# Logits of the second attention layer: one product per head over 48 stacked rows, with keys and queries moved through DRAM

**Profile.** One profiled execution on the slowest core, in us unless ns is written; L12 is line 12 of the kernel. 1 busy time (PEld: TensorE's weight loads), 2 busy tenths in 40 slices (PEclk: granted clock), 3 DMA queues, 4 the chain that ended last, 5 costly groups with the idle time before them and its releaser, 6 DMA issues.

```text
span 580.2 us, 14052 instructions
## 1 busy us (share of the span) xinstructions
PE 526.4 (91%) x4608; PEld 390.3 (67%) x4609; DVE 377.4 (65%) x1247; ACT 336.2 (58%) x1019; POOL 240.4 (41%) x252
## 2 busy tenths in 40 slices
PE   6679999999898999999989788999999999889996
PEld 4567777777565676667766565777777777656774
DVE  0456677765366894445534777888888887648753
ACT  2466787865250653333322397888888888747330
POOL 4164566645002464697518874463552030012000
PEclk9789999999798999999999999999999999898999
DMA  7346100000391125122111110111110000000002
GB/s 227 101 129 228 50 25 24 23 24 24 108 407 57 46 85 206 64 72 73 45 44 48 29 38 18 34 42 29 29 46 17 12 16 21 2 25 1 7 28 60
DMA packets 25346, 37.20 MB, mean 64 GB/s; under 512 B 8654, under 2 KB 19638, under 8 KB 24446
## 3 DMA queue, kind: packets, MB, share of 16 engines
q1 hardware_dynamic: 19580, 21.36, 12.0%
q0 software_dynamic: 2880, 6.82, 4.2%
q10 hardware_dynamic: 2836, 8.37, 4.0%
HBM read 26.19 MB, written 6.36 MB: 56 GB/s over the span
## 4 chain that ended last, share of the span: by engine, by line
PE 58%; DVE 13%; ACT 8%; issue 7%; DMA 7%; SPq 4%; DVEq 0%; ACTq 0%
PE pair L803 6%; PE pair L966 5%; PE pair L686 5%; PE bank L813 4%; PE bank L703 4%; ACT eup L1287 3%; DMA tiles<-in_edn 3%; PE bank L633 3%; DMA h<-in_txt 3%; PE bank L539 2%; DVE eup L1736 2%; PE pair L865 2%; PE pair L843 2%; PE pair L514 2%; PE bank L933 2%
## 5 line engine op out<-in xcount | busy, mean ns | idle before, releaser
L1287 ACT ACTIVATE eup<-eup,mn 82x164 f32<-82x164 f32 x256 | 107.8, 423 | 32.4 <-DVE mn L1736 32.1
L1736 DVE CUSTOM_DVE_ANT_0 eup<-pair,qb 82x164 f32<-82x164 f32 x256 | 69.9, 319 | 18.6 <-PE pair L803 18.0
L803 PE MATMUL pair<-edn,eup 128*82 128x492 f16 (+1 forms) x288 | 69.4, 350 | 4.4 <-DVE h L1548 3.2
L813 PEld LDWEIGHTS bank<-ident,eup 82*82 82x82 f32 x512 | 44.2, 121 | 29.0 <-ACT eup L1287 14.2
L813 PE MATMUL bank<-ident,eup 82*82 82x82 f32 x512 | 53.2, 237 | 9.9 <-ACT eup L1287 5.7
L1287 ACT ACTIVATION_READ_ACCUMULATOR eup<-eup,mn 82x1 f32 x256 | 48.4, 189 | 0.0
L686 PE MATMUL pair<-eup,tiles 128*128 (+1 forms) x252 | 45.5, 326 | 0.0
L2068 POOL DMA_INDIRECT tiles<-routed_out,slot x32 | 32.0, 1001 | 27.8 <-DMA routed_out<-tiles 19.2
L514 PE MATMUL pair<-qb,eup 64*82 64x164 f32 x384 | 39.8, 318 | 3.3 <-ACT eup L1084 2.8
L1455 DVE COPY_PREDICATED eup<-cmask,pair 82x656 f32<-82x656 int32 x32 | 29.1, 909 | 19.9 <-PE pair L514 19.1
L803 PEld LDWEIGHTS pair<-edn,eup 128*82 128x82 f16 x288 | 29.5, 117 | 18.2 <-issue 4.2
(11 more groups left out here) (288 smaller groups left out, 1303.3 us busy)
## 6 DMA issues: line engine op xcount, KB each, us to landing
eup<-in_eup ACTq DMA_DIRECT2D x4, 1536.0 KB, 11.4
routed_out<-tiles SPq DMA_DIRECT2D x28, 128.0 KB, 1.7
x2T<-x2Ts SPq DMA_DIRECT2D x15, 164.0 KB, 2.3
eup<-in_w SPq DMA_DIRECT2D x2, 1024.0 KB, 8.2
eup<-in_edn SPq DMA_DIRECT2D x2, 768.0 KB, 10.3
tiles<-in_edn SPq DMA_DIRECT2D x2, 768.0 KB, 14.8
rows_in<-x2s SPq DMA_DIRECT2D x8, 160.0 KB
out<-h SPq DMA_DIRECT2D x8, 160.0 KB
```

The source lines that it names most:

```text
L803: last = mm(bank[4 + u % 2][0:TT, 0:w * T], q1[p][:, kw, half, t * TT:(t + 1) * TT], kb[p][:, kx, half, n:n + w, :], start=(i == 0), stop= ...
L813: last = nc.tensor.transpose(bank[6 + u % 2][0:TT, (kt * w + i) * TT:(kt * w + i + 1) * TT], ring[u % 4][0:TT, i, kt * TT:(kt + 1) * TT], ...
L1287: ins = acte(ring[u % 4][0:TT, i, :], ring[u % 4][0:TT, i, :], ACT.Exp, scale=-1.0, bias=mn[:, col:col + 1], accum_out=rsum[p][:, col:col ...
L1736: ins = v.tensor_tensor_reduce(out=ring[u % 4][0:TT, i, :], in0=bank[4 + u % 2][0:TT, i * T:(i + 1) * T], in1=fade[t][:, half * HH + n + i ...
```

**Timings so far.**

| | us |
|---|---|
| median of three runs | 582.48 (581.35 to 582.78) |
| the profiled execution | 582.05, span 580.2 |
| TensorE busy, whole span | 526.4 (91%) |
| VectorE busy, whole span | 377.4 (65%) |
| ScalarE busy, whole span | 336.2 (58%) |
| 440 to 480 us: TensorE, ScalarE, VectorE busy | 38.58, 34.89, 34.62 of 40 |
| `probs` (L1287), the costliest group: 256 exponentials | 107.8, 423 ns each |
| the logits' products (L803): 288 | 69.4 |

**Computes.**

```python
def _L1_attn_ref(x, qkv_w, qkv_b, out_w, out_b, decay_alpha):
    qkv = (x @ qkv_w.T + qkv_b).reshape(B, T, 3, NHEAD, HEAD_DIM).transpose(2, 0, 3, 1, 4)
    q, k, v = (qkv[0], qkv[1], qkv[2])
    logits = jnp.einsum('bhqd,bhkd->bhqk', q, k) / SCALE
    dist = jnp.abs(pos[None, :] - pos[:, None])
    logits = logits - jax.nn.softplus(decay_alpha)[:, None, None] * dist[None]
    attn = jax.nn.softmax(logits, axis=-1)
    out = jnp.einsum('bhqk,bhkd->bhqd', attn, v)
    return out.transpose(0, 2, 1, 3).reshape(B, T, D) @ out_w.T + out_b
```

**Modification.** Keys and queries are written, high and low parts, to a tensor in DRAM, and come back as stacks: each head's 16 rows three times one below the other, on partitions 0 to 47, keys as high, high, low and queries as high, low, high. One product over these 48 rows per head gives the sum of the three. All eight steps use this, the first too; the mask, the masked blocks and the zeroing of their buffer go. In a step, the turning and projection of the next element's keys and queries stand one to three units earlier, and before the first step both halves of a shared down-projection are done. On ScalarE `norm1` moves to unit 1 (from 2), `turned1` to 3 (from 4), `keys1` to 5 (from 6), `queries1` to 6 (from 9); on VectorE `stats` to 1 (from 2), `normed` to 2 (from 3), `turned1` to 4 (from 5), `keys_low` to 6 (from 7), `queries_low` to 7 (from 10).

```diff
-        kb = [ednf[:, i * KC * HH * T:(i + 1) * KC * HH * T].bitcast(f16).rearrange("p (k c h t) -> p k c h t", k=2, c=KC, h=HH) for i in range(2)]
+        ROWS = 3 * HD
+        KST, QST = range(2)
+        stack = [[ednf[0:ROWS, (2 * i + x) * KC * HH * T // 2:(2 * i + x + 1) * KC * HH * T // 2].bitcast(f16).rearrange("p (h c t) -> p h c t", h=HH, c=KC)
+                  for x in range(2)] for i in range(2)]
+        kq_dram = nc.dram_tensor("keys_queries", (2, HH, HD, 2, KC * T), f16, kind="Internal").ap()
...
-            def key_blocks(b):
+            KPARTS, QPARTS = (0, 0, 1), (0, 1, 0)
+            def stacked(b):
+                since(sp, s_sps, NU1 * (b - 1))
                 sp.wait_ge(s_k1p, b + 1)
-                since(sp, s_sps, NU1 * (b - 1))
-                for n in range(HH):
-                    rows = slice(n * HD, (n + 1) * HD)
-                    sp.dma_start(kblocks[b % 2][rows, :, n, :], ksb1[rows, :, :]).then_inc(s_kbd, 16)
-            sp.wait_ge(s_kz, 2)
-            key_blocks(1)
-            key_blocks(2)
+                since(sp, s_kst, 48 * b)
+                sp.dma_start(kq_dram[KST].rearrange("h d k n -> (h d) (k n)"), ksb1[:, :, :].rearrange("p x t -> p (x t)")).then_inc(s_stkout, 16)
+                sp.wait_ge(s_stkout, 32 * b + 16)
+                for i, k in enumerate(KPARTS):
+                    sp.dma_start(stack[b % 2][KST][i * HD:(i + 1) * HD, :, :, :].rearrange("p h c t -> p h (c t)"),
+                                 kq_dram[KST, :, :, k, :].rearrange("h d n -> d h n")).then_inc(s_kst, 16)
+                sp.wait_ge(s_q1p, b + 1)
+                since(sp, s_qst, 48 * b)
+                sp.dma_start(kq_dram[QST].rearrange("h d k n -> (h d) (k n)"), q1[b % 2][:, :, :, :].rearrange("p k c t -> p (k c t)")).then_inc(s_stkout, 16)
+                sp.wait_ge(s_stkout, 32 * b + 32)
+                for i, k in enumerate(QPARTS):
+                    sp.dma_start(stack[b % 2][QST][i * HD:(i + 1) * HD, :, :, :].rearrange("p h c t -> p h (c t)"),
+                                 kq_dram[QST, :, :, k, :].rearrange("h d n -> d h n")).then_inc(s_qst, 16)
+            stacked(0)
+            stacked(1)
+            stacked(2)
...
-            def logits1(b, p, u, first):
+            def logits1(b, p, u):
                 half, t, n, w = UNITS1[u]
                 if u == 0:
-                    pe.wait_ge(s_q1p, b + 1)
-                if first and u % (NU1 // 2) == 0:
-                    pe.wait_ge(s_kb, 2 * half + 2)
-                elif u == 0:
-                    pe.wait_ge(s_kbd, 16 * HH * b)
+                    pe.wait_ge(s_kst, 48 * (b + 1))
+                    pe.wait_ge(s_qst, 48 * (b + 1))
                 since(pe, s_min, NU1 * b + u - 1)
-                for i, (kw, kx) in enumerate(PRODUCTS):
-                    last = mm(bank[4 + u % 2][0:TT, 0:w * T], q1[p][:, kw, half, t * TT:(t + 1) * TT], kb[p][:, kx, half, n:n + w, :],
-                              start=(i == 0), stop=(i == 2))
+                for i in range(w):
+                    last = mm(bank[4 + u % 2][0:TT, i * T:(i + 1) * T], stack[p][QST][:, n + i, half, t * TT:(t + 1) * TT],
+                              stack[p][KST][:, n + i, half, :], start=True, stop=True)
                 last.then_inc(s_sps, 1)
...
                     if first and u == 1:
-                        shared_down(GR - 1, 1)
                         pe.wait_ge(s_hsh, 2 * GR)
...
-                        if u == 4:
+                        if u == 3:
                             turn1(b + 1)
+                        elif u == 5:
+                            keys1(b + 1)
                         elif u == 6:
-                            keys1(b + 1)
-                        elif u == 9:
                             queries1(b + 1)
...
             shared_down(GR - 1, 0)
+            shared_down(GR - 1, 1)
             step1(0, 0, first=True)
...
-            def first_keys(half):
-                dve.wait_ge(s_kz, 1)
-                dve.wait_ge(s_k1p, 1)
-                for k in range(2):
-                    o = KC * k + half
-                    v.tensor_tensor(kb[0][:, k, half, :, :], ksb1[:, o:o + 1, :].to_broadcast([P, HH, T]), heads[:, :, :],
-                                    ALU.mult).then_inc(s_kb, 1)
-            g.memset(ednf[:, KC * HH * T:2 * KC * HH * T], 0.0).then_inc(s_kz, 1)
-            pool.wait_ge(s_kz, 2)
```

More of the change, by code:

```diff
@@ L78, in early_fusion_kernel @@
         ident = sb("ident", [P, P])
-        hmask = sb("hmask", [P, HH])
         gmask = sb("gmask", [P, GH])
@@ L244, in early_fusion_kernel @@
         ednf = edn[:, :, :].rearrange("p j n -> p (j n)")
-        kb = [ednf[:, i * KC * HH * T:(i + 1) * KC * HH * T].bitcast(f16).rearrange("p (k c h t) -> p k c h t", k=2, c=KC, h=HH) for i in range(2)]
-        kblocks = [ednf[:, i * KC * HH * T:(i + 1) * KC * HH * T].bitcast(f16).rearrange("p (x h t) -> p x h t", x=2 * KC, h=HH) for i in range(2)]
+        ROWS = 3 * HD
+        KST, QST = range(2)
+        stack = [[ednf[0:ROWS, (2 * i + x) * KC * HH * T // 2:(2 * i + x + 1) * KC * HH * T // 2].bitcast(f16).rearrange("p (h c t) -> p h c t", h=HH, c=KC)
+                  for x in range(2)] for i in range(2)]
         hid.append(ednf[:, 0:FFC * GN].rearrange("p (j n) -> p j n", j=FFC))
@@ L265, in early_fusion_kernel @@
         b2c = sb("b2c", [P, KC])
-        heads = sb("heads", [P, HH, T], f16)
         xpart = [tiles[:, (2 + i) * KC * GN:(3 + i) * KC * GN].bitcast(f16).rearrange("p (k c n) -> p k c n", k=2, c=KC) for i in range(2)]
@@ L280, in early_fusion_kernel @@
         s_xTp1 = sem("xT1_parts")
-        s_q1ps, s_k1ps, s_v1ps, s_q1, s_k1, s_v1, s_kb, s_q1p, s_k1p, s_kbd, s_kz, s_hb = [sem(n) for n in ("q1_ps", "k1_ps", "v1_ps", "q1_sb", "k1_sb", "v1_sb", "k1_masked", "q1_parts", "k1_parts", "k1_blocks_in", "k1_buffers", "h_biased")]
+        s_q1ps, s_k1ps, s_v1ps, s_q1, s_k1, s_v1, s_stkout, s_q1p, s_k1p, s_kst, s_qst, s_hb = [sem(n) for n in ("q1_ps", "k1_ps", "v1_ps", "q1_sb", "k1_sb", "v1_sb", "rows1_out", "q1_parts", "k1_parts", "k1_stacked", "q1_stacked", "h_biased")]
         s_sps, s_min, s_p, s_ptps, s_pv1 = [sem(n) for n in ("logits1_ps", "logits1_sb", "probs", "probsT_ps", "pv1_ps")]
@@ L428, in _ @@
                 if b + 3 < B:
-                    key_blocks(b + 3)
+                    stacked(b + 3)
             for b in range(B):
@@ L872, in step1 @@
                 for u in range(NU1):
-                    logits1(b, p, u, first)
+                    logits1(b, p, u)
                     if first and u == 1:
-                        shared_down(GR - 1, 1)
                         pe.wait_ge(s_hsh, 2 * GR)
@@ L1018, in _ @@
             act.dma_start(gmask[:, :], a["gmask"]).then_inc(s_mask, 16)
-            act.dma_start(hmask[:, :], a["hmask"]).then_inc(s_mask, 16)
             act.dma_start(cmask[:, :, :], a["cmask"]).then_inc(s_mask, 16)
@@ L1261, in turned1, with keys1 @@
                 nc.scalar.copy(xnTp[:, 0, :, :].rearrange("p c t -> p (c t)"), bank[0][:, 0:KC * T]).then_inc(s_xT1, 1)
-            def keys1(b, second=False):
+            def keys1(b):
                 act.wait_ge(s_k1ps, b + 1)
[L1265 to L1268, removed]
+                since(act, s_stkout, 32 * b - 16)
                 for o in range(KC):
@@ L1274, in queries1 @@
                 act.wait_ge(s_q1ps, b + 1)
-                since(act, s_sps, NU1 * (b - 1))
+                since(act, s_stkout, 32 * (b - 1))
                 for o in range(KC):
@@ L1320, in step1 @@
                         turned4(b - 2)
-                    if first and u == 1:
-                        norm1(1)
                     if not final:
-                        if u == 2 and not first:
+                        if u == 1:
                             norm1(b + 1)
-                        elif u == 4:
+                        elif u == 3:
                             turned1(b + 1)
+                        elif u == 5:
+                            keys1(b + 1)
                         elif u == 6:
-                            keys1(b + 1, second=first)
-                        elif u == 9:
                             queries1(b + 1, 1 - p)
@@ L1519, in _ @@
             queries(0)
-            dve.wait_ge(s_mask, 48)
+            dve.wait_ge(s_mask, 32)
             queries_masked(0, 0)
@@ L1811, in step1 @@
                         if u == 1:
-                            first_keys(1)
                             stats(1, nch, s_mv1, st, mv, s_comb)
@@ L1821, in step1 @@
                     if not (first or final):
-                        if u == 2:
+                        if u == 1:
                             stats(b + 1, nch, s_mv1, st, mv, s_comb)
-                        elif u == 3:
+                        elif u == 2:
                             dve.wait_ge(s_rstd1, b + 2)
@@ L1828, in step1 @@
                     if not final:
-                        if u == 5:
+                        if u == 4:
```

(16 more changed lines are left out.)

**Estimate beforehand.** ScalarE, about 19 us of work a step, was to replace TensorE as the bound. Gains of 0.7 us in six or seven steps and near 2 in the last (-6) plus 4.6 at the start gave -1.4: 581 us, range 572 to 592.

**Effect.** Change in run time: +13.2%.

The changed kernel takes 663.12 us (median of 4 runs, 656.59 to 668.88) against 582.63 us (581.35 to 586.12): a ratio of 1.132, 95% interval 1.125 to 1.139. It is 80 us slower; 581 was forecast. The ratio is taken from fast runs alone, and the slowest of the four, 668.88 us, is not among them. Its runs spread over 12 us, those of the kernel before over 5.

What follows compares the result with a forecast made beforehand.

Steps and rivals of the forecast that it cites:

- the price of TensorE's work: Second layer's attention steps: 32 products take 2.8 us against 8.7 for 36 before; TensorE loses 4 to 6 us a step.
- The transfers: In each attention step: 9.7 us through DRAM from the keys' low parts to the last stacked query; a step settles near 21.
- the start: Before the first attention step: nothing hides the transfers, TensorE passes its second unit at about 336, not 331.4: +4.6 us.
- The way to the other side: In every attention step: each DRAM round trip takes 2 us longer and the step waits: 592 us; slower 0.40.

Runs made afterwards that it cites:

- the run with full work in the array and no transfers: Changed kernel with each head's product issued three times, over 128 partitions, and without the transfers of keys and queries: 613.4 us, ratio 1.053.
- the run with full work in the array: Changed kernel with each head's product issued three times and over 128 partitions in place of 48, transfers kept: 620.9 us, ratio 1.057.

**Why the prediction was wrong.**

**The main cause is TensorE's clock.** The new products use 48 rows of the array in place of 128 and pass a third of the columns, and with them the chip granted TensorE half its clock, 1.2 in place of 2.4 GHz, through most of the attention steps: a mean of 0.59 of full speed between 340 and 500 us where the kernel before had 1.00. Everything else that TensorE does there got slower with it; the turning products went from 237 to 318 ns each. What shows it: the kernel before with its logits' products cut to 48 of the 128 rows, so that five of eight heads lose their logits, and nothing else touched, took 715.8 us at a clock of 0.53 (one run; 585.3 us without the edit). The changed kernel with its products over 128 rows and three times over, so with 512 more of them, took 620.9 us at 0.90 in place of 663.1. So 42 of the 80 us go with the rows and columns taken away, and this is what remains after the added products are paid for. Rows are the larger part: with 128 rows alone the changed kernel took 628.6 us at 0.75, with three times the columns on 48 rows 734.8 us at 0.51. On 128 rows the columns show too: the kernel before with one product in three fell to 0.81 and took 597.7 us, though there TensorE also waited more, which that run does not separate.

**The step that failed first: the price of TensorE's work was taken as fixed.** The prediction priced the new products at 88 ns from rows at full clock, took 4 to 6 us a step off TensorE, and made ScalarE the bound at about 19 us of work a step. At full clock the price was near: in the run with 128 rows, three times the products and no transfers (mean clock 0.96) a product took 97 ns (57.5 us for 594 between 340 and 500 us). At half clock, from 480 to 540 us of the changed kernel, it took 220 (12.3 us for 56). Nor did the prediction give TensorE's other products a new price: a projection of 164 columns, 88 ns before, took 157 there. TensorE stayed the bound, busy 154.3 of 160 us between 340 and 500 us, and ScalarE only 101. A step took 24 to 35 us, not 21.

The busy row does not show which clock TensorE gets. In the kernel before with 48 rows it was busy 159.65 of 160 us at 0.53; in the run with full work in the array and no transfers it was busy 138.24 at 0.96. The Trainium skill, in "TensorE: Matmul & The Clock Gate", section "What's actually happening", says that the clock is set by how busy TensorE has lately been. With busy read as time with an instruction in flight, these traces do not agree with it.

**The step that was left out: the order.** The change moves the next element's norm and projections one to three units earlier. The prediction used this to see how much time the transfers had and gave it no price. The kernel before in that order, with its own products and transfers, took 605.9 us: 22.5 us more. VectorE does the norm, the reciprocal and its spreading in a row, ScalarE runs dry (waits of 40.2 us in place of 22.9), then TensorE does, and its clock dips to 0.94 in the mean. Of the 22.5 us, 22 lie in the steps that prepare a next element; the last one, which has none, takes 18.5 us in place of 18.6. How much of it is the waits and how much the lower clock was not taken apart. The spreading itself takes 1,343 ns in place of 422 while GpSimd's addition runs. The Trainium skill, in "SBUF — State Buffer", section "Who interferes with whom", has VectorE copies in some modes and GpSimd share a pair of ports that one of them holds for a whole instruction. The trace agrees: the addition runs from 408.63 to 409.92 us and the copy, started at 408.85, ends 0.29 us after it. In the changed kernel the six copies beside such an addition take 1.32 to 1.33 us, and the last two, at 557.87 and 581.65 us, with none beside them, 0.42.

**The transfers: sized nearly right in the steps, too small at the start.** The prediction took 9.7 us from the low parts to the last stacked query. In a middle step the keys went out at 414.43 and the last three loads were issued from 420.00 to 421.25; with 2.7 us to land (1.9 was forecast from smaller transfers) that is 9.5 us. The middle steps of the changed kernel never wait for them, because TensorE is slow; in the run with full work in the array it waits 4.6 us for them between 340 and 500 us. At the start the stack was forecast for about 331 us and TensorE's first product started at 333.5, after a wait of 4.8 us; it passes its second unit 8.2 us later than before, where 4.6 were forecast. Leaving all transfers out took the changed kernel from 663.1 to 651.2 us in one run, about as much as its own runs spread, and the run with full work in the array from 620.9 to 613.4.

**The way to the other side was the wrong one.** Slower was given a chance of 0.40, at 592 us and by round trips that take longer. The direction came out so, but not for that reason, and the range of 572 to 592 us missed by 71 us.

The account: 42.2 us for the rows and columns (663.1 - 620.9), 7.5 for the transfers (620.9 - 613.4; 5.5 when each is taken against the kernel before beside it, and their intervals overlap), 22.5 for the order (605.9 - 583.4), and 7.5 left between 605.9 and 613.4, which hold the cutting of 36 products into 96, the first step's projection done earlier, and whatever these parts do to each other. That last part was not taken apart, and the parts need not add up in another order: the clock makes them depend on each other.

**What to carry to other kernels.**

A full busy row does not mean a full clock: read the two together. Before cutting work from a TensorE that is the bound at full clock, ask what is left in the array in that stage: a kernel that drops two products of three, or packs them into 48 rows, as here, can lose more on all its other products than it saves. When a diff also moves work between units, price the move by itself: read what the engine off the critical path would do in a row, and what it releases on GpSimd at that moment.

**What the runs showed of the hardware that was not expected.**

- Rows in use count for the clock. The same instruction stream with the logits' products on 48 rows in place of 128 went from a clock of 1.00 to 0.53 with TensorE busy 99.8% of the stretch (340 to 500 us). Only 48 and 128 rows were compared. An earlier stage of the kernel before, from 100 to 140 us, gives a third of TensorE's busy time (12.9 of 38.1 us) to float32 products on 64 rows and has a clock of 1.00.
- More columns on few rows did not help: three times the logits' products on 48 rows had a clock of 0.51, once 0.59.
- Less work can take more time. One logits' product in place of three, on 128 rows, made the kernel 14 us slower (597.7 us in one run against 583.7, clock 0.81).
- Filler can pay. Running each stacked product over 80 rows more, which the logits do not need, took 34 us off the changed kernel (663.1 to 628.6 us). Those rows held what an earlier stage had left; with zeros in them the kernel was not run. The key blocks of the kernel before are zero in the 112 rows that are not the head's own, and it had a clock of 1.00.
- The changed kernel, which goes back and forth between the two clocks, spread more: 656.6 to 668.9 us for four runs, with a mean clock of 0.823 in the shortest and 0.802 in the longest; 581.4 to 586.1 for four of the kernel before.
- A VectorE copy of 82 x 512 float32 took 422 ns alone and 1,343 ns beside a GpSimd addition that had started 0.2 us ahead of it.
